# One block by banks for the two neighbour averages, the two layers and the last norm

**Trace summary.** The page is one execution under the profiler, slowest core; times in us unless marked ns, Lnnn a source line. Parts: engine busy times, 40 slices in busy tenths (PEclk is TensorE's granted clock), DMA queues, the critical chain, the costliest instruction groups (busy, mean ns, idle before and its releaser), DMA issues. The chain is left out here.

```text
span 2292.8 us, 43438 instructions
## 1 busy us (share of the span) xinstructions
PE 1856.6 (81%) x16035; PEld 1418.4 (62%) x16036; DVE 1761.2 (77%) x1796; ACT 1188.8 (52%) x2187; POOL 122.4 (5%) x224
## 2 busy tenths in 40 slices
PE   3566666699778988889888898884999999798793
PEld 2466666344566766667666676673888887455452
DVE  4999998000589999999999999956888887671474
ACT  1466666000577777777777777655666665101001
POOL 4000000100000000000000000000000000110120
PEclk9899999799999999999999999967999999899896
DMA  3598999999043134441344413343555550790691
GB/s 110 152 251 250 250 251 250 240 272 272 15 117 103 39 94 116 117 106 35 93 116 117 108 35 91 90 105 68 115 125 127 120 115 1 328 408 18 270 417 56
DMA packets 482537, 341.78 MB, mean 149 GB/s; under 512 B 322664, under 2 KB 474496, under 8 KB 475824
## 3 DMA queue, kind: packets, MB, share of 16 engines
q1 hardware_dynamic: 478096, 337.57, 52.6%
q10 hardware_dynamic: 3664, 1.68, 0.3%
q0 software_dynamic: 720, 1.77, 0.3%
HBM read 214.05 MB, written 126.94 MB: 149 GB/s over the span
## 5 line engine op out<-in xcount | busy, mean ns | idle before, releaser
L1195 ACT ACTIVATE exponentials<-gr_ps,att_cols 128x256 f32<-128x256 f32 (+1 forms) x1300 | 487.6, 486 | 183.2 <-PE gr_ps L1050 180.6
L1050 PE MATMUL gr_ps<-ident,gr_r 128*128 128x128 f32 (+1 forms) x2500 | 379.1, 291 | 69.1 <-DVE gr_r L1402 67.2
L1050 PEld LDWEIGHTS gr_ps<-ident,gr_r 128*128 128x128 f32 (+1 forms) x2500 | 284.5, 148 | 150.7 <-issue 126.1
L1083 PE MATMUL gr_ps<-exponentials,heads 128*33 128x128 f32 (+1 forms) x5000 | 358.0, 277 | 14.1 <-DVE exponentials L1408 14.1
L1408 DVE SCALAR_TENSOR_TENSOR exponentials<-exponentials,gr_count_t 128x3072 f32<-128x3072 f32 (+1 forms) x104 | 341.2, 3281 | 25.4 <-ACT exponentials L1195 24.6
L1369 DVE CUSTOM_DVE_ANT_0 gr_unread<-gr_src_rows,gr_closed 128x3125 bf16<-128x3125 f32 (+1 forms) x100 | 344.3, 3443 | 12.8 <-ACT gr_src_rows L1249 12.5
L519 PE MATMUL bm_ps<-bm_hot 128*100 128x100 bf16 (+1 forms) x3168 | 222.6, 226 | 120.3 <-DVE bm_hot L477 119.2
L1083 PEld LDWEIGHTS gr_ps<-exponentials,heads 128*33 128x33 f32 x5000 | 250.6, 112 | 78.2 <-issue 51.1
L519 PEld LDWEIGHTS bm_ps<-bm_hot 128*100 128x100 bf16 x3168 | 206.1, 126 | 136.9 <-DVE bm_hot L477 136.9
L553 ACT ACTIVATE bm_stage<-bm_ps 96x800 f32<-96x800 f32 x264 | 206.0, 829 | 137.9 <-PE bm_ps L519 136.7
L759 PE MATMUL sage_ps<-sage_counts,sage_parts 128*128 128x400 bf16 x1200 | 207.2, 337 | 14.9 <-DVE sage_counts L793 14.9
(11 more groups left out here) (304 smaller groups left out, 1894.2 us busy)
## 6 DMA issues: line engine op xcount, KB each, us to landing
sage_ring<-count_by_source SPq DMA_DIRECT2D x50, 1600.0 KB, 9.8
adjacency<-bm_stage SPq DMA_DIRECT2D x264, 300.0 KB, 3.2
count_pair<-adjacency SPq DMA_DIRECT2D x37, 1600.0 KB, 8.8
count_by_source<-gr_count_t SPq DMA_DIRECT2D x12, 3200.0 KB, 17.2
gr_src_rows<-adjacency SPq DMA_DIRECT2D x20, 1600.0 KB, 15.0
ar_counts<-adjacency SPq DMA_DIRECT2D x13, 1600.0 KB, 8.4
gr_count_t<-adjacency SPq DMA_DIRECT2D x5, 1600.0 KB, 14.8
count_by_source<-gr_count_t SPq DMA_DIRECT2D x1, 1600.0 KB, 11.8
```

The source lines that it names most:

```text
L1050: last = pe.transpose(ps[:, i % RINGS, c:c + n], r[0:n, slot(g, h) + j, s * P:(s + 1) * P], k.ident[0:n, 0:n])
L1083: last = pe.matmul(ps[j * PAIR:j * PAIR + C + 1, 7, 0:rows(g)], heads[:, h, s, :], e[:, s, c:c + rows(g)], start=s == 0, stop=s == NT - 1, ...
L1195: last = act.activation(e[:, s, places(g, h)], ps[:, i % RINGS, c:c + w], ACT.Exp, bias=cols[:, h, s:s + 1])
```

**Timings so far.**

| what | value |
|---|---|
| median of 3 runs | 2292.35 us (2290.55 to 2293.96) |
| profiled execution, its own time | 2294.51 us |
| its span | 2292.8 us |
| busy PE, DVE, ACT, POOL | 1856.6, 1761.2, 1188.8, 122.4 us |
| mean granted TensorE clock | 0.944 |
| products of the two sweeps (L759), busy | 207.2 us, x1200 |
| rounding of count tiles (L793), busy, mean of one | 93.8 us, 1875 ns |
| first sweep, first to last product | 1969.96 to 2074.1 us |
| second sweep, first to last product | 2149.57 to 2252.7 us |

**Reference program.**

```python
def _mean_aggregate(x, src, dst):
    msg_sum = jax.ops.segment_sum(x[src], dst, num_segments=N_NODES)
    deg = jax.ops.segment_sum(jnp.ones((src.shape[0],), x.dtype), dst, num_segments=N_NODES)
    return msg_sum / jnp.maximum(deg, 1.0)[:, None]

def _sage_conv(x, src, dst, w_l, b_l, w_r):
    return _mean_aggregate(x, src, dst) @ w_l + b_l + x @ w_r

# fourth layer and last norm
h = jax.nn.relu(_sage_conv(x, src, dst, w1_l, b1, w1_r))      # 128 -> 256
g = jax.nn.sigmoid(_sage_conv(h, src, dst, w2_l, b2, w2_r))   # 256 -> 128
out = _layernorm(x + g)
```

**Patch.** The four blocks become one, `sage_rows`. The five buffers of the count ring are shared with the attention sweep (two of `pair`, three new), and the first five tiles of the fourth layer are fetched at the end of that sweep; tile 0 is also opened, rounded and split there. Inside the block, the sums of each bank are signalled when the last tile has passed it, and scaling, the two layers, the copy of Y, the bias, the gate and the blend go bank by bank. The weights are loaded at the block's start by the ACT queue. The second sweep's first five tiles are loaded, opened and rounded during the dense products. X is added to the gate by PE, in PSUM, and the last norm goes in three groups of tiles, each with its own store. The first product of each bank starts the sum, in place of products with zeros.

```diff
-def attend_rows(nc, k, deg, pair):
+def attend_rows(nc, k, deg, ring, ring_in, left_head, parts_head, counts_head):
...
-        more = sb("ar_counts", [P, RING - 2, NP])
-        counts = [more[:, 0], more[:, 1], pair[:, 0], pair[:, 1]]
+        counts = [ring[4], ring[1], ring[2], ring[3]]
...
+            load_sources(sp, k, ring[0], 0).then_inc(ring_in[0], 16)
+            for u in range(1, UN):
+                sp.wait_ge(weighed, (NT - UN + u) * 2 + (2 * RING + 2))
+                load_sources(sp, k, ring[u], u).then_inc(ring_in[u], 16)
...
+            pool.wait_ge(ring_in[0], 16)
+            pool.tensor_tensor(ring[0][:, 0:P], ring[0][:, 0:P], k.ident[:], ALU.subtract).then_inc(head_opened, 1)
+            pool.wait_ge(last_by_dve, 1)
+            pool.tensor_copy(left_head, k.X[:, 0, :])
...
+                if not exists(t, 1):
+                    dve.wait_ge(head_opened, 1)
+                    dve.tensor_copy(counts_head[:], ring[0])
...
+            for i in range(PARTS):
+                whole = left[:, 0, :] if i else k.X[:, 0, :]
+                steps.step(dve.tensor_copy(parts_head[:, i, :], whole))
+                if i < PARTS - 1:
+                    steps.step(dve.tensor_tensor(left[:, 0, :], whole, parts_head[:, i, :], ALU.subtract))
...
+def sage_rows(nc, k, ring, ring_in, left, parts, counts_head):
...
+        own_t = agg
+        gate = hidden[:, 0]
+        T = hidden[:, 1].rearrange("p (t d) -> p t d", d=D)
...
+        def last_bank(t):
+
+            return min(NCW - 1, ((t + 1) * P - 1) // CW)
+
+        def wait_sums(eng, n, b):
+
+            if b < NCW - 1:
+                eng.wait_ge(bank_summed, n * (NCW - 1) + b + 1)
+            else:
+                eng.wait_ge(used, UN + (n + 1) * NT)
 
...
+            sp.dma_start(inv_deg[:], k.inv_deg_d.partition_broadcast(P)).then_inc(inv_in, 16)
+            with sp.Fori(1, LAPS) as lap:
+                for u in range(UN):
+                    t = lap * UN + u
+                    sp.wait_ge(used, t + 1)
+                    load_sources(sp, k, ring[u], t).then_inc(ring_in[u], 16)
+            with sp.Fori(0, LAPS) as lap:
+                for u in range(UN):
+                    t = lap * UN + u
+                    sp.wait_ge(used, t + (NT + 1))
+                    load_sources(sp, k, ring[u], t).then_inc(ring_in[u], 16)
+            for n, (first, end) in enumerate(GROUPS):
+                sp.wait_ge(rows_ready, n + 1)
+                full = min(end, NT - 1)
+                sp.dma_start(k.out[first * P:full * P, :].rearrange("(t p) d -> p t d", p=P), T[:, first:full, :]
+                             ).then_inc(stored, 16)
+            sp.dma_start(k.out[(NT - 1) * P:N, :], T[0:REST, NT - 1, :]).then_inc(stored, 16)
+            sp.wait_ge(stored, (len(GROUPS) + 1) * 16)
+
+        @block.gpsimd
+        def _(pool):
+            pool.memset(eps[:], EPS_LN).then_inc(eps_set, 1)
+
+            def copy_left(nodes, n, t, u):
+                pool.wait_ge(used, t + (n * NT + 1))
+                pool.tensor_copy(left[:, u, :].unsqueeze(1), nodes[:, bass.ds(t, 1), :]).then_inc(left_ready, 1)
+
+            def open_own(n, lap, t, u):
+                pool.wait_ge(ring_in[u], lap * 16 + (n * LAPS * 16 + 16))
+                own = ring[u][:, bass.ds(t * P, P)]
+                pool.tensor_tensor(own, own, k.ident[:], ALU.subtract).then_inc(opened, 1)
+
+            pool.sem_inc(left_ready, 1)
+            pool.sem_inc(opened, 1)
+            for u in range(1, UN):
+                copy_left(k.X, 0, u, u)
+                open_own(0, 0, u, u)
+            with pool.Fori(1, LAPS) as lap:
+                for u in range(UN):
+                    copy_left(k.X, 0, lap * UN + u, u)
+                    open_own(0, lap, lap * UN + u, u)
+            for u in range(UN):
+                open_own(1, 0, u, u)
+            for u in range(UN):
+                pool.wait_ge(y_out, u // PER_BANK + 1)
+                copy_left(Y, 1, u, u)
+            pool.wait_ge(y_out, YB)
+            with pool.Fori(1, LAPS) as lap:
+                for u in range(UN):
+                    copy_left(Y, 1, lap * UN + u, u)
+                    open_own(1, lap, lap * UN + u, u)
 
...
+            pe.sem_inc(used, UN)
+
+            def sums(n, u, left_parts, right, opens=False, signals=False):
+                for b in range(NCW):
+                    if opens and n:
+                        pe.wait_ge(own_out, b + 1)
+                    for i, part in enumerate(left_parts):
+                        last = pe.matmul(ps[:, b, 0:CW], part, right[:, columns(b)], start=opens and i == 0, stop=True,
+                                         skip_group_check=True)
+                    if signals and b < NCW - 1:
+                        last.then_inc(bank_summed, 1)
+                last.then_inc(used, 1)
+
+            def each_tile(n, tile):
+                for u in range(UN):
+                    tile(n, u, u, opens=u == 0)
+                with pe.Fori(1, LAPS - 1) as lap:
+                    for u in range(UN):
+                        tile(n, lap * UN + u, u)
+                for u in range(UN):
+                    tile(n, (LAPS - 1) * UN + u, u, signals=u == UN - 1)
+
+            def few_tile(n, t, u, opens=False, signals=False):
+                if n and isinstance(t, int) and t < UN:
+                    pe.wait_ge(split, (NT + t + 1) * STEPS)
+                else:
+                    pe.wait_ge(rounded, t + (n * NT + 1))
+                sums(n, u, [parts[:, u, i, :] for i in range(PARTS)], counts[u], opens, signals)
+
...
+            over_edges(0)
+            pe.wait_ge(weights_in, 7 * 16)
             for h in range(2):
                 for b in range(NCW):
                     if h:
                         pe.wait_ge(hid, b + 1)
+                    else:
+                        pe.wait_ge(scaled, b + 1)
+                    pe.matmul(ps[:, b, 0:CW], w1l[:, h * D:(h + 1) * D], agg[:, columns(b)], start=True, stop=False)
+                    pe.matmul(ps[:, b, 0:CW], w1r[:, h * D:(h + 1) * D], k.XT[:, columns(b)], start=False, stop=True
+                              ).then_inc(made, 1)
+            for j in range(YB):
+                for t in range(j * PER_BANK, min(NT, (j + 1) * PER_BANK)):
+                    pe.wait_ge(hid, NCW + last_bank(t) + 1)
+                    c = t % PER_BANK * D
+                    for h in range(2):
+                        last = pe.matmul(ps[:, j, c:c + D], hidden[:, h, t * P:(t + 1) * P], w2l[:, h], start=h == 0,
+                                         stop=True, skip_group_check=h > 0)
+                last.then_inc(y_made, 1)
             for b in range(NCW):
+                pe.wait_ge(y_out, min(b + 1, YB))
                 for h in range(2):
+                    last = pe.matmul(ps[:, b, 0:CW], w2r[:, h], hidden[:, h, columns(b)], start=h == 0, stop=h == 1)
+                last.then_inc(own_made, 1)
+            over_edges(1)
+            for j in range(YB):
+                for t in range(j * PER_BANK, min(NT, (j + 1) * PER_BANK)):
+                    pe.wait_ge(gated, last_bank(t) + 1)
+                    c = t % PER_BANK * D
+                    pe.matmul(ps[:, j, c:c + D], gate[:, t * P:(t + 1) * P], k.ident[:], start=True, stop=True)
+                    last = pe.matmul(ps[:, j, c:c + D], k.ident[:], k.X[:, t, :], start=False, stop=True,
+                                     skip_group_check=True)
+                last.then_inc(blended, 1)
 
         @block.vector
         def _(dve):
+            steps = Chain(dve, chain)
+
+            def split_tile(n, t, u):
+                dve.wait_ge(left_ready, t + (n * NT + 1))
+                for i in range(PARTS):
+                    dve.tensor_copy(parts[:, u, i, :], left[:, u, :]).then_inc(split, 1)
+                    if i < PARTS - 1:
+                        dve.wait_ge(split, t * STEPS + (n * NT * STEPS + 2 * i + 1))
+                        dve.tensor_tensor(left[:, u, :], left[:, u, :], parts[:, u, i, :], ALU.subtract).then_inc(split, 1)
+                        dve.wait_ge(split, t * STEPS + (n * NT * STEPS + 2 * i + 2))
+
+            def round_tile(n, t, u):
+                dve.wait_ge(opened, t + (n * NT + 1))
+                dve.tensor_copy(counts[u], ring[u]).then_inc(rounded, 1)
+
+            def later_laps(n):
+                with dve.Fori(1, LAPS) as lap:
+                    for u in range(UN):
+                        split_tile(n, lap * UN + u, u)
+                        round_tile(n, lap * UN + u, u)
+
+            def first_lap():
+                dve.sem_inc(split, STEPS)
+                dve.sem_inc(rounded, 1)
+                for u in range(1, UN):
+                    split_tile(0, u, u)
+                    round_tile(0, u, u)
+
+            flag = dve.value_load(k.many[0:1, 0:1], min_val=0, max_val=1)
+            with dve.If(flag < 1):
+                first_lap()
+                later_laps(0)
```

(163 more changed lines are left out.)

85 lines of the change are left out of this document (8 added, 77 removed).

**After the run.** Change in run time: -2.3%.

| | before | after |
|---|---|---|
| median | 2291.45 us (4 runs, 2289.94 to 2293.96) | 2239.64 us (4 runs, 2236.98 to 2242.01) |
| ratio, 95% interval | | 0.9773, 0.9756 to 0.9789 |
| profiled execution, its span | 2294.51, 2292.8 us | 2237.89, 2236.2 us |
| mean granted TensorE clock | 0.944 | 0.958 |

A forecast was written before the change was run, and what follows sets the result against it. TensorE was taken to pace both sweeps, which stay; the time around them goes. Savings of 8 + 8 + 2.5 + 7 + 12 + 2.5 + 14 = 54 us gave 2238 us, range 2230 to 2248.

The forecast's parts named there:

- First start: From the last turned features to the first sweep's first product, 11.3 us: load, opening, rounding of tile 0 move earlier; 8 us saved.
- Gap behind the first sweep: Between the first sweep and the first layer: 8.7 us for scaling and weights go to about 0.5, saving 8.
- branches: Possible smaller miss anywhere in the changed stretches: branches of the engines cost a few us each.
- Slow part of the first layer: First layer's products, 24.2 us at a clock of 0.90: they lose their part at reduced clock, 2.5 us saved.
- Projections: Dense products between the sweeps: 29.6 us become 22, as Y is copied bank by bank and the clock holds; 7 saved.
- the wait before the second sweep: 12.9 us ahead of the second sweep nearly vanish: five first tiles rounded meanwhile, zero opening dropped; 12 us saved.
- Second sweep at full clock from its start: At the second sweep's start: TensorE no longer restarts at half clock, 2.5 us saved.
- The end: From the last product to the span's end: some 40 us of whole-tensor passes go by banks to near 26; 14 saved.
- the miss of 11 us: Behind the second sweep: the blend, now 50 products instead of 25 turns, might run at half clock, costing 11 us.
- The strongest way to a slower kernel: Both unbroken stretches get only half clock, the second sweep's 100 us double, time near 2338 us; chance of slower 0.02.

**Why the prediction was right.**

The prediction was 2238 us, with 2230 to 2248 as the range; 2239.64 was measured. The main cause of the measured outcome: TensorE paces both sweeps over the count tiles, and the change left the sweeps alone (103.0 and 101.7 us against 104.1 and 103.1) but took away the time around them, in which TensorE waited for one load or one whole-tensor pass after the other. From the last turned features of the layer ahead to the end, 334.1 us became 280.2; the medians fell by 51.8 us, from 2291.45 to 2239.64. That it is the overlap, and not the merging of four blocks, was shown by undoing the four overlaps inside the one block: it then took 2299.45 us against 2290.15 of the kernel before. Ahead of the last product of the second sweep that kernel was 2 us faster than the kernel before, and that is all that the merged block brought without overlap; behind it the new form of the end cost 12 us.

- *First start, 8 us, by preparing tile 0 in the sweep ahead.* Right: 11.2 us became 2.4. With this part alone undone the kernel took 2248.0 us, and the start 11.4. The preparation did fit into VectorE's gaps: the rounding of tile 0, 1.81 us, ran where VectorE waits for the products of the last attention tiles, and the wait behind it still lasted 5.8 us.
- *Gap behind the first sweep, 8.7 us to 0.5.* This term was mis-sized: 2.8 us remained, 5.9 were saved. The prediction left 0.5 us there; it named branches as a possible miss of a few us, and counted none here. The trace names no releaser for the wait ("issue"), but the record of TensorE's branch at the end of the sweep does show it: the branch took 5.8 us, and ended 1.5 us behind the landing of a packet of instructions. With the second sweep's loads held back until layer 1 had begun, and nothing else changed, the branch took 3.3 us, the gap was 0.3 us and the kernel took 2234.88 us. So the prefetch that the change adds for the second sweep cost about 4 us at this place: 2.5 in the gap and 1.4 in layer 1, which then started at half clock.
- *Slow part of the first layer, 2.5 us.* It saved 1.8 (24.8 to 23.0), and 0.7 of that was a wait behind the layer, not clock: the layer still ran its first 2.8 us at half clock, because of the gap ahead of it, where it had been 4.8.
- *Projections, 7, and the wait before the second sweep, 12.* Right: together 41.9 us became 21.9. With all waits between the sweeps made whole again the kernel took 2257.07 us; with the second sweep's first tiles prepared late, 2248.19.
- *Second sweep at full clock from its start, 2.5 us.* This term was mis-sized too: 1.4 measured. The second sweep of the kernel before had run at half clock for 2.9 us only; it is the first sweep that had 5.0 us of it.
- *The end, 14 us.* 14.7 measured, with the steps where they were put: the gate ended 5 us after the last product, the blend 12, the rows 21 (forecast 20), the span 25.4 (26). The blend ran at a granted clock of 1.00, so the miss of 11 us that the prediction named for it did not come. What the prediction did not see is how much hangs on the banks there. With the same operations but whole-tensor waits the end took 50.9 us, 11 more than in the old form, and the kernel 2262.97 us.
- *The strongest way to a slower kernel, half clock through the second sweep.* It did not happen: the granted clock there was 1.00.

The clock's own share is small, though it counts as a gain of overlap and not beside it. Counting what the same products took less (sweep 1: 1.1, layer 1: 1.2, own part: 3.2, sweep 2: 1.4), it is 6.9 of the 53.9 us. The rest is waiting for loads, for other engines' passes and for the ends of blocks. The products with zeros that were dropped (1.7 and 2.8 us) had run while TensorE would have waited for a load, so no gain is shown for them. In the kernel before TensorE had stood still for 8.7 us ahead of the first layer and for 3.6 ahead of the own part, and restarted at 0.50, the 1.2 GHz level, each time; after, it went from Y through the own part into sweep 2 without a pause, at 1.00. The Trainium skill, in "TensorE: Matmul & The Clock Gate", "Part 1: The HAM clock gate", says that the clock gate follows how busy the engine has been recently. The trace agrees, with 0.50 behind those two waits and 1.00 where there was none.

Terms of 54 us were forecast and 53.9 measured in the stretches. That they agree so closely is luck: the gap, the slow part of the first layer and the second sweep's start fell short by 2.1, 0.7 and 1.1 us, and the first start, the stretch from the projections to the second sweep, the end and 1.1 us of the first sweep, which the prediction did not count, made it up. The first sweep gained because it began with 2.8 us at half clock, where it had been 5.0.

**What to carry to other kernels.**

When one engine paces two long sweeps, read what stands between its last product of one and its first of the next, in the row of that stretch: those are the microseconds that a prefetch or a bank-wise drain can take, and they add up part by part. Merging blocks was worth 2 us by itself here; it is how this kernel came by its overlap, and no run has the one without the other. An operation that is dearer on its own (50 products in place of 25 turns and one addition) can still win when it streams behind the banks, but then the gain hangs on every wait being per bank. And a prefetch is better started behind a place where the pacing engine leaves a branch than across it: here that was worth 3.9 us.

**What the runs showed of the hardware.**

TensorE's branch at the end of the first sweep ended 2.5 us later when the DMA engines were full. Its record, in the changed kernel with the second sweep's loads in flight (duration in ns, then the start):

```profile
L2016 PEldq COMPARE_BRANCH  x1: 5796/5796/5796, 2058.3 to 2058.3; - x1
```

The same branch with later loads:

```profile
L2017 PEldq COMPARE_BRANCH  x1: 3311/3311/3311, 2059.3 to 2059.3; - x1
```

It began 3.2 us ahead of the end of the last product in both. So it kept TensorE 2.6 us beyond the last product in the first, and 0.1 us in the second. The gap was 2.79, 2.75 and 3.09 us in three kernels with the loads in flight (DMA share 1.04 in the first), and 0.29 and 0.37 us in two kernels that loaded later (the other two waited there for all banks to be scaled, and their gap was 4.2 us).

The profile has a queue for instructions. With the loads in flight, between 2061.5 and 2062 us, behind the last product at 2061.45, it and the load queue moved (queue, kind: packets, MB, share of the stretch):

```profile
q1 hardware_dynamic: 17, 0.20, 95.9%
q8 instruction: 1, 0.02, 11.2%
```

With later loads, near 2060.2 us, 2.3 us ahead of the last product at 2062.50:

```profile
q8 instruction: 1, 0.02, 56.1%
```

All seven traces of the changed kernel and its variants agree on this packet. It took 0.9 to 1.0 us in each, and the branch ended 1.5 us behind its landing in each (1.48 to 1.52). In the four with the loads in flight it began 0.1 to 1.1 us behind the last product, and the branch took 5.8 to 6.7 us; in the three without, it began 2.3 us ahead of it, and the branch took 3.3 to 3.4 us. So what TensorE waited for is a fetch of instructions, and it came late when the loads were in flight. What held the packet back on its way is not recorded; that it queued behind the packets of the loads is likely, and was not shown. The Trainium skill, in "Runtime: NRT & Kernel Launch", section "Instruction fetch mechanics", says that a taken branch to a target outside the window of pages forces a DMA fetch before execution goes on. The trace agrees: the branch did not end before the packet had landed, in any of the seven.
